# A mixed sequence kernel on one core: projection and expert blocks run on without a break, a straight-line step stage with its tables loaded earlier, and two reorderings in retrieval

### Which function is being tuned?

```python
x = layernorm(x + attention(x))        # decayed linear attention, rms norm, sigmoid gate, then "@ out_w.T"
x = layernorm(x + mixture(x))          # 2 shared and 16 routed experts, relu(x @ w1 + b1) @ w2, gated
x = layernorm(x + state_space(x))      # low rank projections, dt = softplus(...), a scan over time
x = layernorm(x + retrieval(x))        # product keys: top 8 of keys, gather, silu, sum of embeddings

# state_space
dt_r, Bm, Cm = split(x @ W_xproj.T + b_xproj)
dt  = softplus(dt_r @ W_dt.T + b_dt)
dA  = exp(dt * A);  dBX = dt * Bm * x     # h_t = dA_t h_(t-1) + dBX_t;  y = sum over states of h * Cm

# retrieval, per token and head
sc, pk  = top_k(sx[:, None] + sy[None, :], 8)
indices = ix * NUM_KEYS + iy taken at pk
z   = silu((h . down_embed[indices]) * softmax(sc))
out = sum of z * up_embed[indices] over heads and slots
```

### What was edited?

1. `projection_phase`: the loop is written out and the work of block i runs into block i+1. There are two sets of banks (the second is two banks that the norm sums used before). DVE scales block i-1 behind cutting pair 2 of block i, PE transposes it behind pair 2, DVE adds it behind pair 5 and takes the statistics there. The first layer norm is then called with the statistics ready.
2. `experts_phase`: likewise one list of 100 tiles, with two `rows` banks in place of three and two sets of sums; ACT copies the sums of block i-1 behind tile 3, PE transposes behind tile 5, DVE adds behind tile 7. SP issues the seven step tables behind the bias and ahead of the first gates.
3. `step_phase`: written out, without loads, with two copies of every buffer; the low-rank product of block i+1 goes ahead of `dt` of block i on PE; the positive part of the softplus is an ACT Relu in place of a DVE operation; the cut of `bc` takes 4 DVE operations in place of 7; the logarithms of two blocks are taken together. Only block 0 of `dtx` is made here.
4. `scan_phase`: POOL makes `dtx` of blocks 1 to 3 in the scan, half-way through the block before.
5. `retrieval_phase`: a one-column Silu on a constant goes behind the four pulls; the Silu itself moves ahead of all but two of the copies of `z`, and is taken twice (bf16 and f32) in place of once and a rounding copy; slots of `found` are ordered by k and then head, so that the inner index of every operand runs through memory.

```diff
@@ projection_phase @@
+        bank = [[s.ps(f"bank{n}") for n in range(KD)], ps_sum[0:KD]]
+        FLIP, ADD = 2, 5
...
-                with pe.Fori(0, NBLK) as i:
-                    pe.wait_ge(scaled, i * KD + KD)
+                for i in range(NBLK):
+                    if i == 1:
+                        pe.wait_ge(rooted, NBLK)
+                    if i >= 2:
+                        pe.wait_ge(scaled, (i - 1) * KD)
...
-                    res.tensor(pe, i, scaled, i * KD + 2 * KD)
+                        if i and a == FLIP:
+                            res.tensor(pe, i - 1, scaled, i * KD)
+                res.tensor(pe, NBLK - 1, scaled, NBLK * KD)
...
+                        if i and a == FLIP:
+                            scale(i - 1)
+                        if i and a == ADD:
+                            dve.wait_ge(x_loaded, 16)
+                            res.vector(dve, i - 1)
+                scale(NBLK - 1)
+                res.vector(dve, NBLK - 1)
@@ experts_phase @@
-        NP = 3
+        NP = 2
+        acc = [[s.ps(f"acc{n}{d}") for d in range(KD)] for n in range(2)]
+        JOBS = [(i, f) for i in range(NBLK) for f in range(FTILES)]
+        KEEP, FLIP, ADD = 3, 5, 7
...
                 sp.dma_start(b1[:, :], D["b1"]).then_inc(small_loaded, 16)
+                load_step_tables(sp, M, D)
+                for n, (i, f) in enumerate(JOBS):
+                    if n >= NG:
+                        sp.wait_ge(gated_ready, n - NG + 1)
...
+                for n in range(len(JOBS) + 2):
+                    if n < len(JOBS):
+                        rows(n)
+                    if n >= 2:
+                        sums(n - 2)
+                    if n >= FTILES and n < len(JOBS) and n % FTILES == FLIP:
+                        res.tensor(pe, n // FTILES - 1, y_ready, n // FTILES * KD)
...
+                    if i and f == KEEP:
+                        keep(i - 1)
...
+                    if i and f == ADD:
+                        res.vector(dve, i - 1)
@@ load_step_tables @@
+    for to, of in ((M.wx[:, :, :], D["wx"].rearrange("(k p) r -> p k r", p=P)), (M.wdt[:, :], D["wdt"]),
+                   (M.bx[:, :], D["bx"][0:DT_RANK, :]), (M.bbc[:, :], D["bx"][DT_RANK:, :]),
+                   (M.bdt[:, :], D["bdt"]), (M.decay[:, :, :], D["a_log"]),
+                   (M.state_rows[:, :], D["state_rows"].bitcast(BF16))):
+        sp.dma_start(to, of).then_inc(M.step_loaded, 16)
@@ step_phase, ACT @@
+                act.wait_ge(M.step_loaded, LOADED)
+                nc.scalar.activation(decay[:, :, :], decay[:, :, :], ACT.Exp).then_inc(a_step, 1)
+                from_rank(0)
+                for i in range(NBLK):
+                    if i + 1 < NBLK:
+                        from_rank(i + 1)
+                    sizes(i)
+                    powers(i)
+                    if i % 2:
+                        logs(i - 1)
+                        logs(i)
@@ step_phase, DVE and POOL @@
+                for i in range(NBLK):
+                    keep(i)
+                    losses(i)
+                    if i % 2:
+                        steps(i - 1)
+                        steps(i)
...
+                pool.wait_ge(dt_ready, KD)
+                nc.gpsimd.tensor_tensor(dtx[:, :, block_of(0)], dt[:, :, block_of(0)], M.xT[:, :, block_of(0)], ALU.mult)
@@ scan_phase, POOL @@
+                    if g % STATES == STATES // 2 and g + STATES < LANES:
+                        later = tokens(g + STATES)
+                        nc.gpsimd.tensor_tensor(dtx[:, :, later], dt[:, :, later], M.xT[:, :, later], ALU.mult
+                                                ).then_inc(dtx_ready, 1)
+                    if g and g % STATES == 0:
+                        pool.wait_ge(dtx_ready, g // STATES)
@@ retrieval_phase, ACT @@
+                    nc.scalar.activation(c_parts[:, 0, :], zs[:, :], ACT.Silu).then_inc(S["c_ready"], 1)
                     nc.scalar.activation(c_whole[:, :], zs[:, :], ACT.Silu).then_inc(S["c_ready"], 1)
-                    after(act, "c_ready", T * 2 + 1)
-                    nc.scalar.activation(c_parts[:, 0, :], c_whole[:, :], ACT.Copy).then_inc(S["c_ready"], 1)
...
+                        nc.scalar.activation(warm[:, :], own[:, :], ACT.Silu)
                     for pair_of in range(2):
                         if live(I + 1):
                             for n in range(PARTS):
                                 for j in (2 * pair_of, 2 * pair_of + 1):
                                     copy_z(I + 1, j, n)
+                                if live(I) and pair_of == 0 and n == 0:
+                                    silu(I)
                             if pair_of == 0:
                                 copy_turned(I + 1)
-                        if live(I) and pair_of == 0:
+                        elif live(I) and pair_of == 0:
                             silu(I)
@@ retrieval_phase, DVE @@
+                    then(nc.vector.tensor_tensor(found[:, :, :, :].rearrange("p a i (k h) -> p (a i) k h", h=RHEADS),
+                                                 hit[:, :, :, :].rearrange("p a i (k h) -> p (a i) k h", h=RHEADS),
+                                                 place16[:, :, :, :].rearrange("p a i h -> p (a i) h").unsqueeze(2)
+                                                 .broadcast_to([P, 2 * K_HEAD, K_HEAD, RHEADS]), ALU.mult))
@@ build @@
-        layernorm_phase(nc, M, stats_ready=False)
-        experts_phase(nc, M, D)
         layernorm_phase(nc, M)
-        scan_phase(nc, M, D)
+        with scope(nc, "st") as st:
+            step_tables(M, st)
+            experts_phase(nc, M, D)
+            layernorm_phase(nc, M)
+            scan_phase(nc, M, D)
```

More of the change, by code:

```diff
@@ L692, in projection_phase @@
         eps = s.sb("eps", [P, 1])
-        bank = [s.ps(f"bank{n}") for n in range(KD)]
         ps_sum = [s.ps(f"sum{n}") for n in range(NBLK)]
+        bank = [[s.ps(f"bank{n}") for n in range(KD)], ps_sum[0:KD]]
         LOADS = 4
@@ L966, in experts_phase, with loads, block_of @@
         res = Residual(nc, M, s, 2.0)
-        def done(i, f):
-            return i * FTILES + (FTILES + f + 1)
-        def loads(i, f):
-            each = [16 * len(gate_segments(n)) for n in range(f % NG, FTILES, NG)]
-            return i * sum(each) + sum(each[:f // NG + 1])
+        JOBS = [(i, f) for i in range(NBLK) for f in range(FTILES)]
+        KEEP, FLIP, ADD = 3, 5, 7
+        def loads(n):
+            return sum(16 * len(gate_segments(JOBS[m][1])) for m in range(n % NG, n + 1, NG))
+        def block_of(i):
+            return slice(i * BLK, (i + 1) * BLK)
         with nc.Block() as block:
@@ new lines, in rows @@
+                def rows(n):
+                    i, f = JOBS[n]
+                    fs = slice(f * P, (f + 1) * P)
+                    pe.wait_ge(x_low, i + 1)
+                    pe.wait_ge(w_low, 2 * f + 2)
+                    if n >= NP:
+                        pe.wait_ge(relu_ready, n - NP + 1)
+                    for c in range(KD):
+                        xs = (slice(None), c, block_of(i))
+                        nc.tensor.matmul(ps_h[n % NP][:, :], w1H[:, c, fs], xH[xs], start=(c == 0), stop=False)
+                        nc.tensor.matmul(ps_h[n % NP][:, :], w1H[:, c, fs], xL[xs], start=False, stop=False)
+                        last = nc.tensor.matmul(ps_h[n % NP][:, :], w1L[:, c, fs], xH[xs],
+                                                start=False, stop=(c == KD - 1))
+                    last.then_inc(h_product, 1)
@@ new lines, in sums @@
+                def sums(n):
+                    i, f = JOBS[n]
+                    if f == 0 and i >= 2:
+                        pe.wait_ge(y_ready, (i - 1) * KD)
+                    pe.wait_ge(low_ready, n + 1)
+                    for d in range(KD):
+                        of = slice(d * P, (d + 1) * P)
+                        to = acc[i % 2][d][:, :]
+                        nc.tensor.matmul(to, w2H[:, f, of], gatedH[n % NH][:, :], start=(f == 0), stop=False)
+                        nc.tensor.matmul(to, w2H[:, f, of], gatedL[n % NH][:, :], start=False, stop=False)
+                        last = nc.tensor.matmul(to, w2L[:, f, of], gatedH[n % NH][:, :],
+                                                start=False, stop=(f == FTILES - 1))
+                    last.then_inc(used, 1)
@@ new lines, in step_phase, with block_of @@
+def step_phase(nc, M, dt, dtx, bc_parts):
+    decay = M.decay
+    with scope(nc, "dt") as s:
+        rank = [s.sb(f"rank{n}", [P, BLK]) for n in range(2)]
+        bc = [s.sb(f"bc{n}", [PARTS * BC, BLK]) for n in range(2)]
+        rest = s.sb("rest", [2 * BC, BLK])
+        size = [s.sb(f"size{n}", [P, KD, BLK]) for n in range(2)]
+        e = [s.sb(f"e{n}", [P, KD, BLK]) for n in range(2)]
+        log = [s.sb(f"log{n}", [P, KD, BLK]) for n in range(2)]
+        one_e = s.sb("one_e", [P, KD, BLK])
+        lost = [s.sb(f"lost{n}", [P, KD, BLK]) for n in range(2)]
```

(18 more changed lines are left out.)

361 lines of the change are left out of this document (153 added, 208 removed).

### What does the profiler show before the change?

One profiled execution on the slowest core, in us unless ns is written; L12 is line 12 of the kernel. 1 busy time (PEld: TensorE's weight loads), 2 busy tenths in 40 slices (PEclk: granted clock), 3 DMA queues, 4 the chain that ended last, 5 costly groups with the idle time before them and its releaser, 6 DMA issues. The chain is left out here.

```text
span 2060.8 us, 44154 instructions
## 1 busy us (share of the span) xinstructions
PE 1772.5 (86%) x16556; PEld 1348.5 (65%) x16556; DVE 1240.7 (60%) x3036; ACT 879.8 (43%) x1538; POOL 475.4 (23%) x428
## 2 busy tenths in 40 slices
PE   6999999999998875999996566667889999998886
PEld 5888888888886663777774122223457777777775
DVE  0034443444444564644444889997198888889975
ACT  4533323333333333444443554453255555555652
POOL 1223332334336006800000276663000000000000
PEclk9999999999999986999998788889899999999998
DMA  2000000000003006323321000000322121212111
GB/s 87 18 2 23 23 19 4 23 23 23 11 12 105 0 0 180 91 87 87 93 87 42 0 1 0 0 0 0 117 84 84 44 84 43 85 43 85 49 79 42
DMA packets 55494, 96.82 MB, mean 47 GB/s; under 512 B 11424, under 2 KB 38176, under 8 KB 52776
## 3 DMA queue, kind: packets, MB, share of 16 engines
q1 hardware_dynamic: 55260, 94.95, 14.4%
q10 hardware_dynamic: 108, 0.15, 0.0%
HBM read 92.57 MB, written 2.51 MB: 46 GB/s over the span
## 5 line engine op out<-in xcount | busy, mean ns | idle before, releaser
L1359 POOL TENSOR_TENSOR sc_sb_bx<-sc_sb_dtx,sc_sb_bs 128x1024 f32<-128x1024 f32 x64 | 150.7, 2355 | 84.0 <-DVE sc_sb_h L1371 70.3
L1833 ACT ACTIVATE re_sb_z<-re_ps_misc 128x512 bf16<-128x512 f32 x192 | 105.8, 593 | 136.3 <-PE re_ps_misc L1647 93.5
L1371 DVE TENSOR_TENSOR_SCAN sc_sb_h<-sc_ps_a,sc_sb_bx 128x512 f32<-128x512 f32 x128 | 150.4, 1207 | 20.8 <-ACT sc_ps_a L1349 20.8
L544 POOL TENSOR_TENSOR g_sb_squares_sum<-g_sb_squares_sum,at_sb_qT 128x512 f32<-128x512 f32 x64 | 81.8, 1278 | 310.2 <-ACT at_sb_qT L475 310.2
L1075 DVE TENSOR_TENSOR mo_sb_gated<-mo_sb_hidden,mo_sb_gate 128x512 f32<-128x512 f32 x100 | 72.5, 725 | 131.5 <-ACT mo_sb_hidden L1045 131.0
L1045 ACT ACTIVATE mo_sb_hidden<-mo_ps_h,mo_sb_b 128x512 f32<-128x512 f32 x100 | 68.8, 688 | 162.2 <-PE mo_ps_h L1003 161.9
L1292 PE MATMUL sc_ps_y<-sc_sb_hc,all_sb_ident 128*128 128x512 f32 x256 | 126.8, 627 | 0.0
L1734 PE MATMUL re_ps_out<-re_sb_up,re_sb_W 128*128 128x256 f32 x512 | 121.1, 381 | 0.9 <-ACT re_sb_W L1818 0.9
L506 DVE COPY at_sb_state<-at_ps_state_sum 128x128 f32<-128x128 f32 x64 | 18.6, 290 | 168.9 <-PE at_ps_state_sum L420 168.9
L1734 PEld LDWEIGHTS re_ps_out<-re_sb_up,re_sb_W 128*128 128x128 f32 x512 | 95.7, 190 | 18.6 <-issue 4.5
L515 DVE SCALAR_TENSOR_TENSOR g_sb_gated<-at_ps_out,at_sb_nw,g_sb_gated 128x512 f32 x64 | 48.1, 751 | 94.3 <-ACT at_sb_qT L475 94.3
(11 more groups left out here) (252 smaller groups left out, 4921.5 us busy)
## 6 DMA issues: line engine op xcount, KB each, us to landing
re_sb_b_all<-re_b SPq DMA_DIRECT2D x16, 2048.0 KB, 8.4
mo_sb_gate<-mo_gates SPq DMA_DIRECT2D x36, 256.0 KB, 3.3
mo_sb_w<-in_w_dram SPq DMA_DIRECT2D x10, 640.0 KB, 9.7
at_sb_w<-in_qkv_w_dram SPq DMA_DIRECT2D x18, 256.0 KB, 3.0
mo_sb_gate<-mo_gates SPq DMA_DIRECT2D x20, 192.0 KB, 2.8
mo_sb_gate<-mo_gates SPq DMA_DIRECT2D x16, 224.0 KB, 3.0
at_sb_tbl<-in_decay_dram SPq DMA_DIRECT2D x18, 193.5 KB, 2.3
mo_sb_gate<-mo_gates SPq DMA_DIRECT2D x20, 160.0 KB, 2.7
```

The source lines that it names most:

```text
L544: nc.gpsimd.tensor_tensor(part, part, qT[n][:, :], ALU.add).then_inc(summed, 1)
L1359: nc.gpsimd.tensor_tensor(bx[g % BXS][:, :, :], dtx[:, :, tokens(g)], bs[g % BSS][:, :].unsqueeze(1).broadcast_to([P, KD, BLK]), ALU.mult) ...
L1371: nc.vector.tensor_tensor_scan(h[g % 2][:, d, :], a[g % 2][d][:, :], bx[g % BXS][:, d, :], 0.0, ALU.mult, ALU.add).then_inc(scanned, 1)
L1833: nc.scalar.activation(z[:, n, :, 4 * j:4 * j + 4, :], misc[j % 2][:, :].rearrange("p (r a t) -> p a r t", r=4, a=2), ACT.Copy).then_inc(S ...
```

### What were the times without the change?

| | us |
|---|---|
| median of 3 runs | 2061.4 (2059.46 to 2062.37) |
| profiled execution, device time | 2062.64 |
| its span in the trace | 2060.8 |
| PE busy | 1772.5 (86% of the span) |
| DVE busy | 1240.7 (60%) |
| ACT busy | 879.8 (43%) |
| POOL busy | 475.4 (23%) |

### What was expected?

PE, 86% busy, bounds most of the kernel, with gaps elsewhere. Savings 13.5 projection + 3.8 norm + 7.5 experts - 3 tables + 23 step + 0 scan + 9 retrieval = 53.8; 2062.6 - 53.8 = 2009 us, range 1995 to 2022.

### Faster or slower?

Run time went down by 2.5%.

The changed kernel takes 2009.35 us (median of 4 runs, 2005.56 to 2011.35) beside 2061.89 for the kernel before (4 runs, 2059.46 to 2062.63) on the same chip: a ratio of 0.9745, 95% interval 0.9728 to 0.9762. The forecast was 2009.0, range 1995 to 2022, faster. The profiled execution took 2005.56 us with a span of 2003.8, so between the two traces 57.0 us went. The sum had said 53.8.

What follows compares the result with a forecast made beforehand.

Steps and rivals of the forecast that it cites:

- Rise tiles: Retrieval tiles with cross projection: DVE's gain of 2.4 us per tile saves 0, since PE is the bound.
- The rival: Retrieval gives nothing: waits marked "issue" are instruction supply, not DVE's marks, and stay; 2018 us, chance 0.15.
- PE's "issue" time growing by over 10 us: Sign, for PE, that would show the prediction wrong.
- Last tiles, 8 of 10.2: Retrieval's five last whole tiles: PE waits 10.2 us before its gathers for DVE's marks; 8 saved.
- Step, 23: Step stage: the scan starts at 1162.7 in place of 1185.8, 23 us saved; best 27, worst 15.
- The walk: Operation-by-operation timing of the step stage from 1121.7 to the scan's start at 1162.7, with ACT as bound, DVE second.
- The rival with PE at its lower clock: Step stage: PE stays at the lower clock, 15 us less saved, 2024 us; chance 0.12.
- Projection, norm, experts: Savings of 13.5 us in the projection, 3.8 net in the first layer norm, 7.5 at the experts' block boundaries.
- the two stalls allowed for (0.6 and 1.3): PE's expected waits for late DVE work: 0.6 us per projection block, 1.3 per experts' block boundary.
- tiles longer than 2.77: Experts: sign that the prediction is wrong, if a tile takes longer than 2.77 us.
- Tables ahead of the gates, -3: Experts' start: seven table DMAs queued first delay the gates, costing 3 us; bounds 0 and 8.
- Scan, 0: Scan: three more POOL multiplies of 2.36 us each fit into its idle time; cost 0, at worst 7.
- The slower rival, straight code that starves PE: Projection, experts, step without loops: instruction fetch costs some 4 us; slower only with large stalls, 2063 and more; chance 0.03.

Runs made afterwards that it cites:

- late_load: Changed kernel with SP issuing the 2 MB spread of the marks only when the gather before is done; 1990.11 us, ratio 0.9663 to the kernel before.
- pad128: Changed kernel with 128 idle semaphore instructions ahead of PE's program, in the load stage; 2020.78 us, one run.
- before_late: Kernel before the change, with the 2 MB spread of the marks issued only when the gather before is done; 2053.17 us, ratio 0.9957.
- silu_old: Changed kernel with the later spread, but the silu's old place on ACT and its rounding copy restored; 1996.0 us, ratio 0.9678 to the kernel before.
- tables_late: Changed kernel with the seven step tables issued behind the gates of the first five tiles instead of ahead; 2003.62 us, one run.

### Why was the prediction right, and where it was wrong?

The time was right to 0.4 us, but that is luck in part: the changed kernel's own runs span 6 us, the same kernel had 2005.64 the second time, and two terms, both in retrieval, were off in opposite ways.

1. **Rise tiles, "that gives nothing: PE is the bound".** The step that failed. DVE's gain did give nothing, but PE did not run on as before: the places in its program where a new packet of instructions begins shifted, and fell into the gather, beside the spread, in four tiles in place of two. 0 was predicted, 10.3 were lost; `late_load`, `pad128`, `before_late` and the packets of q8 show the cause. The rival had the kind right (supply of instructions), yet put it where it would only leave waits standing in the last tiles, and not as a cost of its own. The sign that was named for it, PE's "issue" time growing by over 10 us, did not show it: in all, that time fell from 21.9 to 14.8, since the waits of the last tiles went while the new stops came. The price per matmul (2.1 ns) was the wrong unit: the cost comes in stops of 2 to 3 us, each worth up to 4.3 in the distance of two gathers.
2. **Last tiles, 8 of 10.2.** 13.6 were saved: 10.2 by DVE's shorter order and 4.7 that the kernel before lost beside its spread, less 1.3 that the changed kernel still has (173.7 - 172.4). The row that said "issue" was read rightly as DVE's marks at the gather's start: that wait stays in `before_late`, nearly goes in `late_load` and is back in `silu_old`.
3. **Step, 23.** 25.3. The walk was right within 2 us, wrong in naming ACT as the bound; DVE sets the end. The rival with PE at its lower clock did not come: the clock was 1.00 as long as PE had work. That the loads' wait had also cost the clock was missing in the argument, though the walk, made at the full clock, contains it.
4. **Table loads.** The 1380 ns of drain for each switch that the Trainium skill gives (ScalarE: Activation LUTs, "What ACT_TABLE_LOAD costs") would by the estimate have made the gain 19. It was more than 23, and the trace shows no such time on either side of the three later loads: ACT's operation before each ends 0.01 to 0.02 us ahead of it.
5. **Projection, norm, experts.** 12.1, 5.2 and 7.5 became 13.7, 5.8 and 7.9 with the tables' delay apart; the two stalls allowed for (0.6 and 1.3) were the error. In the projection there is none, in the experts about 0.6. A tile takes 2.79 us there ((930.05 - 896.53) / 12 by relu's starts) in place of 2.77, so the sign "tiles longer than 2.77" came, by 0.02 and some 2 us in all; why was not tried. Differences of 0.4 to 0.6 are below what one trace of these stages can tell.
6. **Tables ahead of the gates, -3.** 3.5 by the rows, 3.7 by `tables_late`, with the spread given there.
7. **Scan, 0.** The stage is 0.6 shorter in the first trace, but over all traces it is 250.6 to 253.3 with the three products and 251.0 to 251.2 without: they cost at most some 2 us, far under the worst of 7.
8. **The slower rival, straight code that starves PE.** Not in projection, experts or step, where a matmul takes 0.23 us; in the gather, which was straight before, and only beside the spread, where the four stops cost 15.6, more than the 4 us that the rival had for all the new code.

### What carries over to other kernels?

When a straight stretch of short matmuls shows stops of a few us that nothing releases, look at what the DMA engines do at that time: a large transfer issued a few us later, behind the dense stretch, can be worth more than a reordering of the work. A gain measured on such a kernel holds the luck of where the program's pieces lie; compare versions with the stops out of both. And a load moved out of a stage gives back the wait and the clock, but has to be queued behind what the earlier stage needs first.

### What did the runs show of the hardware that was not expected?

PE stops for 2.0 to 3.1 us in the midst of straight code when a 2 MB spread holds the DMA engines at 0.9 and more; the stops are the same in each execution of a program, move by a tile with 128 idle instructions, and go when the spread is issued behind the gather, some 6 to 7 us later in the tile. They lie whole multiples of 256 instructions apart, and each ends 1.4 to 1.6 us (1.2 to 1.5 in `pad128`) behind the landing of a 16384-byte packet of the instruction queue. The Trainium skill (Runtime: NRT & Kernel Launch, "Instruction fetch mechanics") has straight code's fetch mostly hidden; for matmuls of 0.23 us the runs agree, for the gather's 192 in 4.8 us beside that transfer they don't. And idle semaphore instructions on PE follow each other every 0.15 us: 128 of them last 19.4 us, and the first stage, whose load took 8.7, ended 11.9 us later.
